# Maxima and denominators over the partitions by GpSimd, weighted sums copied out unscaled, two banks for the context's transposes

**Profiler page.** One profiled execution on the slowest core, in us unless ns is written; L12 is line 12 of the kernel. 1 busy time (PEld: TensorE's weight loads), 2 busy tenths in 40 slices (PEclk: granted clock), 3 DMA queues, 4 the chain that ended last, 5 costly groups with the idle time before them and its releaser, 6 DMA issues. The chain is left out here.

```text
span 1546.6 us, 19705 instructions
## 1 busy us (share of the span) xinstructions
PE 1442.0 (93%) x6882; PEld 1143.7 (74%) x6882; DVE 1072.9 (69%) x1532; ACT 724.2 (47%) x1252; POOL 345.9 (22%) x320
## 2 busy tenths in 40 slices
PE   6999999999999999999999999999999987887458
PEld 4677888888888888888888888888888865664233
DVE  5355676767676767676767676767776767774976
ACT  4344444444444444444354545444444435644645
POOL 3221212221212122222221222222122222232520
PEclk9999999999999999999999999999999999997668
DMA  6462341334143423342434243424331344793000
GB/s 228 171 243 90 113 146 59 109 106 146 59 123 110 136 65 110 113 143 69 131 122 132 77 123 119 133 72 135 123 120 56 105 155 156 273 244 83 0 1 28
DMA packets 143426, 182.78 MB, mean 118 GB/s; under 512 B 12488, under 2 KB 82632, under 8 KB 143328
## 3 DMA queue, kind: packets, MB, share of 16 engines
q1 hardware_dynamic: 140640, 178.90, 36.2%
q0 software_dynamic: 2688, 2.62, 1.1%
HBM read 147.40 MB, written 36.70 MB: 119 GB/s over the span
## 5 line engine op out<-in xcount | busy, mean ns | idle before, releaser
L688 DVE TENSOR_TENSOR p_lo<-scores,p_hi 128x512 fp32r<-128x512 f32 (+1 forms) x208 | 272.0, 1308 | 275.4 <-ACT p_hi L629 275.4
L761 POOL TENSOR_TENSOR acc<-scores,acc 128x512 f32<-128x512 f32 (+1 forms) x176 | 229.2, 1302 | 794.4 <-ACT scores L622 794.3
L98 PE MATMUL psum<-p_hi,nat_hi 128*128 128x512 f32 (+1 forms) x832 | 338.2, 406 | 11.5 <-DVE p_lo L688 9.8
L622 ACT ACTIVATE scores<-scores 128x512 f32<-128x512 f32 (+1 forms) x208 | 131.3, 631 | 454.2 <-DVE scores L681 454.2
L98 PE MATMUL psum<-aq_hi,ct_hi 128*128 128x512 f32 (+1 forms) x832 | 329.0, 395 | 0.0
L100 PE MATMUL psum<-p_hi,nat_lo 128*128 128x512 f32 (+1 forms) x832 | 327.6, 394 | 0.0
L99 PE MATMUL psum<-p_lo,nat_hi 128*128 128x512 f32 (+1 forms) x832 | 326.7, 393 | 0.0
L100 PE MATMUL psum<-aq_hi,ct_lo 128*128 128x512 f32 (+1 forms) x832 | 325.4, 391 | 0.0
L99 PE MATMUL psum<-aq_lo,ct_hi 128*128 128x512 f32 (+1 forms) x832 | 324.9, 390 | 0.0
L98 PEld LDWEIGHTS psum<-p_hi,nat_hi 128*128 128x128 f32 (+1 forms) x832 | 157.8, 190 | 45.5 <-DVE p_lo L688 14.2
L100 PEld LDWEIGHTS psum<-p_hi,nat_lo 128*128 128x128 f32 (+1 forms) x832 | 157.6, 189 | 34.9
(11 more groups left out here) (209 smaller groups left out, 1428.7 us busy)
## 6 DMA issues: line engine op xcount, KB each, us to landing
nat_raw<-in_ctx SPq DMA_DIRECT2D x192, 256.0 KB
rawt<-in_ctx SPq DMA_DIRECT2D x96, 256.0 KB
aq_raw<-in_L_ffn_w SPq DMA_DIRECT2D x64, 256.0 KB, 3.4
ctx_sums<-ostage SPq DMA_DIRECT2D x16, 1024.0 KB, 6.3
sums_raw<-ctx_sums SPq DMA_DIRECT2D x32, 512.0 KB, 7.1
absorbed_q<-stage SPq DMA_DIRECT2D x32, 448.0 KB, 3.1
aq_raw<-absorbed_q SPq DMA_DIRECT2D x56, 256.0 KB, 3.3
w_quantised<-w_out SPq DMA_DIRECT2D x32, 128.0 KB, 3.0
```

The source lines that it names most:

```text
L98: mm(out, wh, xh, start=first, stop=False)
L622: act.activation(scores[0:r, n % SCORES, :], scores[0:r, n % SCORES, :], ACT.Exp).then_inc(s_exp, 1)
L688: dve.tensor_tensor(p_lo[0:r, n % PTILES, :], scores[0:r, n % SCORES, :], p_hi[0:r, n % PTILES, :], ALU.subtract).then_inc(s_plo, 1)
L761: pool.tensor_tensor(acc[0:r, u % 2, :], scores[0:r, n % SCORES, :], before, ALU.add).then_inc(s_sum, 1)
```

**Old kernel.**

| | whole span | stretch 140 to 1330 us |
|---|---|---|
| length | 1546.6 us | 1190.0 us |
| TensorE matmul busy | 1442.0 us | 1172.46 us |
| VectorE busy | 1072.9 us | 847.03 us |
| ScalarE busy | 724.2 us | 547.61 us |
| GpSimd busy | 345.9 us | 248.97 us |
| TensorE clock granted, share of full | 0.965 | 0.99 |

**Reference program.**

```python
# x: (8, 64, 512), ctx_1024: (8, 1601, 512); 16 heads of 64
xn = _layernorm(x, ln_gamma, ln_beta)
q = (xn @ w_q).reshape(B, SQ, NUM_HEADS, DIM_HEAD)
k, v = jnp.split(context @ w_kv, 2, axis=-1)          # reshaped to heads
scores = jnp.einsum('bqhd,bkhd->bhqk', q * SCALE, k)
attn = jax.nn.softmax(scores, axis=-1)
out = jnp.einsum('bhqk,bkhd->bqhd', attn, v).reshape(B, SQ, INNER)
return (out @ w_out + b_out) * jnp.tanh(gate[0])
```

**Modification.** The maximum and the sum over the partitions are made by one GpSimd instruction each, on all 512 columns, in place of two sets of four transposes, a reduction, a repetition and a copy each. The maximum's instruction follows the running sum of tile 10 of the unit before (the last maximum is taken in that slot), the sum's that of tile 2 of the unit after. The weighted sums are copied out of PSUM unscaled, two banks by ScalarE and two by VectorE; VectorE inverts the denominators (512 columns on all partitions, in two halves) in slots 5 and 6 of the next unit, scales in slots 7 and 8, and the store follows. The score tiles have 19 buffers, not 17. The transposes of the context alternate between two banks. In the last part the first two pieces of the sums, not three, are split ahead of the last unit's sums; behind those two VectorE waits for the last denominators, inverts and scales, and then goes on with the pieces.

```diff
-SCORES = KT + LEAD
+SCORES = KT + LEAD + 2
...
-    MISC, TURN = 3, 2
+    turn = lambda m: banks[2 + m % 2]
...
+    def out_of_pv(eng, u, i):
+        eng.wait_ge(s_pv, KT * (u + 1))
         if u:
-            act.wait_ge(s_o, C * u)
-        act.activation(rec[:, :], banks[MISC], ACT.Copy).then_inc(s_rec, 1)
+            eng.wait_ge(s_st, 16 * u)
+        for c in (2 * i, 2 * i + 1):
+            ins = eng.tensor_copy(ostage[:, c, :], banks[4 + c]) if i else eng.activation(ostage[:, c, :], banks[4 + c], ACT.Copy)
+            ins.then_inc(s_raw[i], 1)
...
     def v_sub(dve, n):
-        r = kr(n % KT)
-        dve.wait_ge(s_mb_out, n // KT + 1)
+        u, r = n // KT, kr(n % KT)
+        dve.wait_ge(s_mb, u + 1)
...
+    def v_invert(dve, u, i):
+        dve.wait_ge(s_den, u + 1)
+        cols = slice(HALF // 2 * i, HALF // 2 * (i + 1))
+        dve.reciprocal(rec[:, cols], rec[:, cols]).then_inc(s_rec, 1)
+
+    def v_scale(dve, u, c):
+        if c == 0:
+            dve.wait_ge(s_rec, 2 * (u + 1))
+            for e in s_raw:
+                dve.wait_ge(e, 2 * (u + 1))
+        dve.tensor_tensor(ostage[:, c, :], ostage[:, c, :], rec[:, :], ALU.mult).then_inc(s_o, 1)
...
+    def g_max(pool, u):
+        pool.wait_ge(s_mx, (KT - 1) * (u + 1))
+        if u >= 2:
+            pool.wait_ge(s_sub, KT * (u - 1))
+        pool.partition_all_reduce(mb[:, u % 2, :], mx[:, u % 2, :], P, bass.bass_isa.ReduceOp.max).then_inc(s_mb, 1)
+
+    def g_den(pool, u):
+        pool.wait_ge(s_sum, (KT - 1) * (u + 1))
+        if u:
+            pool.wait_ge(s_o, C * u)
+        pool.partition_all_reduce(rec[:, :], acc[:, u % 2, :], P, bass.bass_isa.ReduceOp.add).then_inc(s_den, 1)
...
+    SCALE, MAX_AFTER, DEN_AFTER = 5, KT - 3, 2
...
-        if n % KT == 0 and 0 < n <= TILES:
-            t_max_rows(pe, n // KT - 1)
-        if g >= 0 and g % KT == KT - 1:
-            t_den_rows(pe, g // KT)
         if g >= 0:
             t_pv(pe, g)
-        if n % KT == 0 and 0 < n <= TILES:
-            t_max_cols(pe, n // KT - 1)
-        if g >= 0 and g % KT == KT - 1:
-            t_den_cols(pe, g // KT)
...
-    EARLY = 3
+    EARLY = 2
...
         for n in range(EARLY):
             piece_low(dve, n)
-        dve_slot(dve, TILES)
+        out_of_pv(dve, UNITS - 1, 1)
+        for i in range(2):
+            v_invert(dve, UNITS - 1, i)
+        for c in range(C):
+            v_scale(dve, UNITS - 1, c)
...
             pro["pool"](pool)
+            g_max(pool, 0)
             for n in range(TILES):
-                if n % KT:
+                u, k = n // KT, n % KT
+                if k:
                     g_sum(pool, n)
+                if k == MAX_AFTER and u < UNITS - 1:
+                    g_max(pool, u + 1)
+                if (u and k == DEN_AFTER and u < UNITS - 1):
+                    g_den(pool, u - 1)
+                if k == 0 and u == UNITS - 1:
+                    g_den(pool, u - 1)
...
+            g_den(pool, UNITS - 1)
             cross_pool(pool)
```

More of the change, by code:

```diff
@@ L163, in build @@
                 ("ct_hi", [P, KT, C, P], F32R), ("ct_lo", [P, KT, C, P], F32R),
-                ("mx", [P, HALF], F32), ("mb", [P, HALF], F32),
+                ("mx", [P, 2, HALF], F32), ("mb", [P, 2, HALF], F32),
                 ("aq_raw", [P, 2, HALF], F32),
@@ L241, in prologue @@
         ("wk_second_hi", [P, HALF_J, D], F32R), ("wk_second_lo", [P, HALF_J, D], F32R)))
-    assert end <= mem.offset["ostage"]
-    stage = mem.put("stage", [P, RING, NB, 2, SQ], F32, at=mem.offset["ostage"])
+    stage = mem.put("stage", [P, RING, NB, 2, SQ], F32, at=end)
     half_bytes = C * HALF * 4
@@ L246, in prologue @@
     wka_lo = mem.put("wk_first_lo", [P, HALF_J, D], F32R, at=mem.offset["aq_lo"] + half_bytes)
-    wk_raw_a = mem.put("wk_raw_first", [P, C, HW], F32, at=mem.offset["ostage"] + (RING - 2) * NB * 2 * SQ * 4)
+    wk_raw_a = mem.put("wk_raw_first", [P, C, HW], F32, at=end + (RING - 2) * NB * 2 * SQ * 4)
     gb = M["gb"]
@@ L531, in attention @@
     s_sc, s_out = sem("scores_done"), sem("scores_copied")
-    s_mx, s_mt, s_mrep = sem("max_step"), sem("max_transposed"), sem("max_repeated")
-    s_mcol, s_mb, s_mb_out = sem("max_column"), sem("max_broadcast"), sem("max_broadcast_copied")
+    s_mx, s_mb = sem("max_step"), sem("max_over_keys_ready")
     s_sub, s_exp, s_phi, s_plo = sem("shifted"), sem("exp_done"), sem("p_hi_ready"), sem("p_lo_ready")
     s_sum = sem("sum_step")
-    s_dt, s_dcol, s_drec, s_drep = sem("sum_transposed"), sem("sum_column"), sem("sum_inverted"), sem("sum_repeated")
-    s_db, s_rec = sem("sum_broadcast"), sem("inverse_copied")
+    s_den, s_rec = sem("sum_over_keys_ready"), sem("sum_inverted")
     s_nhi, s_nlo = sem("nat_hi_ready"), sem("nat_lo_ready")
@@ L541, in attention @@
     s_pv, s_o, s_st = sem("pv_tile_done"), sem("sums_scaled"), sem("sums_stored")
+    s_raw = [sem("sums_copied_act"), sem("sums_copied_dve")]
     ctx_dram = A["ctx_1024"]
-    MISC, TURN = 3, 2
+    turn = lambda m: banks[2 + m % 2]
+    turn_chunks = lambda m: turn(m).rearrange("p (c n) -> p c n", c=C)
     def load_rawt(sp, m):
@@ L599, in a_ct @@
             act.wait_ge(s_sc, 2 * KT * (b - 1) + KT + k + 1)
-        act.activation(ct_hi[:, k, :, 0:r], banks[TURN].rearrange("p (c n) -> p c n", c=C)[:, :, 0:r],
+        act.activation(ct_hi[:, k, :, 0:r], turn_chunks(m)[:, :, 0:r],
                        ACT.Copy).then_inc(s_ct_hi, 1)
@@ L611, in a_scores @@
         act.activation(scores[0:r, n % SCORES, :], banks[n % 2][0:r, :], ACT.Copy).then_inc(s_out, 1)
[L613 to L617, removed]
     def a_exp(act, n):
@@ L642, in a_aq @@
         act.activation(aq_hi[:, (v + 1) % 2, i, :], aq_raw[:, q % 2, :], ACT.Copy).then_inc(s_aq_hi, 1)
-    def a_rec(act, u):
-        act.wait_ge(s_db, u + 1)
+    def out_of_pv(eng, u, i):
+        eng.wait_ge(s_pv, KT * (u + 1))
         if u:
-            act.wait_ge(s_o, C * u)
-        act.activation(rec[:, :], banks[MISC], ACT.Copy).then_inc(s_rec, 1)
+            eng.wait_ge(s_st, 16 * u)
+        for c in (2 * i, 2 * i + 1):
+            ins = eng.tensor_copy(ostage[:, c, :], banks[4 + c]) if i else eng.activation(ostage[:, c, :], banks[4 + c], ACT.Copy)
+            ins.then_inc(s_raw[i], 1)
     def v_ct(dve, m):
@@ L654, in v_ct @@
         dve.wait_ge(s_ct_hi, m + 1)
-        dve.tensor_tensor(ct_lo[:, k, :, 0:r], banks[TURN].rearrange("p (c n) -> p c n", c=C)[:, :, 0:r],
+        dve.tensor_tensor(ct_lo[:, k, :, 0:r], turn_chunks(m)[:, :, 0:r],
                           ct_hi[:, k, :, 0:r], ALU.subtract).then_inc(s_ct_lo, 1)
@@ L662, in v_max @@
         if k == 1:
-            if u:
-                dve.wait_ge(s_mb, u)
+            if u >= 2:
+                dve.wait_ge(s_mb, u - 1)
             before = scores[:, (n - 1) % SCORES, :]
@@ L667, in v_max @@
             dve.wait_ge(s_mx, (KT - 1) * u + k - 1)
[L668 to L676, removed]
+            before = mx[0:r, u % 2, :]
+        dve.tensor_tensor(mx[0:r, u % 2, :], scores[0:r, n % SCORES, :], before, ALU.max).then_inc(s_mx, 1)
     def v_sub(dve, n):
-        r = kr(n % KT)
-        dve.wait_ge(s_mb_out, n // KT + 1)
-        dve.tensor_tensor(scores[0:r, n % SCORES, :], scores[0:r, n % SCORES, :], mb[0:r, :], ALU.subtract).then_inc(s_sub, 1)
+        u, r = n // KT, kr(n % KT)
+        dve.wait_ge(s_mb, u + 1)
+        dve.tensor_tensor(scores[0:r, n % SCORES, :], scores[0:r, n % SCORES, :], mb[0:r, u % 2, :], ALU.subtract).then_inc(s_sub, 1)
     def v_plo(dve, n):
@@ L755, in g_sum @@
             if u >= 2:
-                pool.wait_ge(s_db, u - 1)
+                pool.wait_ge(s_den, u - 1)
             before = scores[:, (n - 1) % SCORES, :]
@@ L767, in t_tr @@
         pe.wait_ge(s_rawt[m % RAWT], 16 * (m // RAWT + 1))
-        if m:
-            pe.wait_ge(s_ct_lo, m)
+        if m >= 2:
+            pe.wait_ge(s_ct_lo, m - 1)
         for c in range(C):
-            ins = pe.transpose(banks[TURN][:, c * P:c * P + r], rawt[0:r, m % RAWT, c * P:(c + 1) * P], ident[0:r, 0:r])
+            ins = pe.transpose(turn(m)[:, c * P:c * P + r], rawt[0:r, m % RAWT, c * P:(c + 1) * P], ident[0:r, 0:r])
         ins.then_inc(s_tr, 1)
@@ L788, in t_scores @@
         ins.then_inc(s_sc, 1)
[L790 to L817, removed]
     def t_pv(pe, n):
@@ L825, in t_pv @@
             if k == 0 and u:
-                pe.wait_ge(s_o, C * (u - 1) + c + 1)
+                pe.wait_ge(s_raw[c // 2], 2 * (u - 1) + c % 2 + 1)
             w = slice(c * P, (c + 1) * P)
@@ L854, in pe_slot @@
             pro["absorb"](pe, m)
-        if n % KT == 0 and 0 < n <= TILES:
-            t_max_rows(pe, n // KT - 1)
-        if g >= 0 and g % KT == KT - 1:
-            t_den_rows(pe, g // KT)
         if g >= 0:
             t_pv(pe, g)
-        if n % KT == 0 and 0 < n <= TILES:
-            t_max_cols(pe, n // KT - 1)
-        if g >= 0 and g % KT == KT - 1:
-            t_den_cols(pe, g // KT)
     def act_slot(act, g):
```

(37 more changed lines are left out.)

**Outcome.** The edit hardly moved the run time (-0.37%).

The changed kernel took 1542.19 us as the median of 13 runs (1539.51 to 1543.6), the kernel before, beside it on the same chips, 1547.35 us (1542.94 to 1550.37). The ratio of the runs taken side by side is 0.9963, with a 95% interval of 0.9953 to 0.9972. That is 0.37% or 5.7 us faster (the two medians alone are 5.2 us apart), where 0.87% had been forecast.

The account below looks back on a forecast made before the run. TensorE was taken to bound the stretch from 140 to 1330 us. From 1545 us, 28 for transposes and 6 for gaps came off, 8 for maximum waits and 13 at the end were added: 1532 us, range 1512 to 1615.

Parts of the forecast that it names:

- stays below its slots: VectorE in every unit: gains the inversions, a few us a unit, yet still fits its slots; no cost in the sum.
- The 8 us charged for waits on the maximum: From the last maximum to the next unit's first shift: GpSimd's latency outlasts the slots, adding 8 us over 15 units.
- TensorE bounds the whole stretch: From 140 to 1330 us TensorE sets the pace, busy 1172 of 1190 us, gaps of some 16 us.
- The price of a set of transposes: On TensorE, a set of four transposes costs about 0.44 us, with the slower start of the matmuls behind it.
- The total of 28 us: On TensorE, removing 64 sets of four transposes saves 28 us.
- a few us: VectorE's added inversions per unit, bounded only from below by a small reciprocal of 0.18 us.
- The all-reduce of 512 columns: On GpSimd, assumed to take about 10 us, 15 with the change between instruction kinds ahead; no row showed it.
- The strongest way to the slower side: All-reduce takes 16 us or more, each unit's first shift waits another 5 to 6: about 1615 us; slower overall 0.42.
- The gaps of the change of code: On GpSimd, changing between all-reduce and ordinary instructions costs perhaps 4 to 5 us before and 7 after.
- The end, 13 us: At the end TensorE stands some 13 us while VectorE awaits the last all-reduce, inverts and scales before splitting the third piece.
- The gaps of 6 us that should close: TensorE's gaps behind the scaled and inverted sums, and part of those before p_lo, should go: 6 us saved.

**Why the change gave 5.7 us where 13 were forecast.**

The step that failed is that VectorE "stays below its slots": what the change adds to VectorE stood in the sum as nothing, and TensorE was taken to set the pace after the change as before it.

The main cause of the outcome is VectorE in the second half of the cross attention. The change takes 64 sets of four transposes off TensorE, and in the first half that is worth what was reckoned: the four units 4 to 7 of the 16, taken from one score copy of ScalarE to the same one four units on, fell from 303.94 to 296.31 us. In the four units 10 to 13, where VectorE also quantises weights, they stayed at 303.52 us (303.81 before). Before the change VectorE had 218.0 us of work there and 69.8 us of waits for the high part of p, 287.8 us in all, 16 us less than the stretch. The change shortened TensorE's side by some 8 us and took VectorE to 239.5 us of work, which with 64 us of that wait fills the 303.5 us. With the inversions alone left out, those four units took 295.53 us and the kernel was 15.5 us faster; with GpSimd's second all-reduce of a unit, that of the sums, left out, 295.72 us and 15.2 us; with half of the quantising left out, 293.83 us (295.59 by TensorE's own matmuls) and 12.5 us. Each touches VectorE only, directly or by what GpSimd does to it, and none changed units 4 to 7 by more than 0.8 us. From unit 8 to the last score copy the first two of these kernels were 12.6 and 13.3 us shorter than the changed one.

That the miss is no larger is in part luck. The 8 us charged for waits on the maximum did not come. Without them the forecast would have been 21 us faster and the miss 15 us, about what either of the first two kernels gave back.

Point by point:

- That TensorE bounds the whole stretch, read from 1172 busy us of 1190. Right for the kernel before, and wrong for the second half of the one after: it says nothing of how close the second engine is. VectorE was 71% busy, and that looks like room. But its instructions run in order, and in every slot (the turn of one tile) it stands at least 1.22 us for ScalarE's high part of p; over the units 10 to 13 that was 69.8 us of 303.8, and it is no room for new work behind it in this order. With the 218.0 us of work that makes 287.8 us, 95%. Whether another order could use these waits was not tried.
- The price of a set of transposes, 0.44 us. Right: with 64 sets put back into the changed kernel (transposes of context tiles made twice) the units 4 to 7 lost 0.41 us a set. The total of 28 us was mis-sized, since in the second half they were worth next to nothing: with the sets put back the units 10 to 13 took 302.56 us, no more than the 303.52 without them, and the whole test cost 14.2 us, half of 28.
- That VectorE "stays below its slots". Wrong, and this is the term that the sum lacked: in the units 10 to 13 VectorE's work grew by 21.5 us. Inverting 512 columns takes 2 x 1.74 us a unit, 13.9 us of it; the forecast had only a reciprocal over four columns of 0.18 us to go by and left it at "a few us". And GpSimd's second all-reduce brings the running sums out late and back to back, which stretched nat_lo (the low part of a context tile) from 0.68 to 1.77 us and the quantising step from 0.48 to 1.52 us where they met them. With the second all-reduce left out the same two instructions had means of 696 and 475 ns, and VectorE's work in the four units fell from 239.5 to 228.1 us. Not all went that way: the low part of p, beside which a running sum lay in nearly every slot before, fell from 68.4 to 54.4 us in these units. The Trainium skill, in "SBUF — State Buffer" under "SBUF: two separate sides", calls the port pair that VectorE and GpSimd share an exclusive lock, held for a whole instruction while the other one blocks, where VectorE's instruction has two SBUF inputs or runs in a two-port mode. The trace agrees for nat_lo, which has two such inputs; the low part of the transposed context, one of whose inputs is in PSUM, never took more than 0.68 us beside a running sum.
- The all-reduce of 512 columns, assumed at 10 us, 15 with the change of code ahead of it (GpSimd's idle time between an all-reduce and an ordinary tensor instruction), and 8 us charged for waits on the maximum. Mis-sized: it takes 1.94 us for a maximum, 7.7 with the change of code ahead of it, inside the 11 to 12 us that the order leaves, and VectorE stood 0.0 us before the first shift. The strongest way to the slower side, 1615 us by a slow all-reduce, did not come: the all-reduce took a fifth of what was assumed, and the loss came from the same engine by another path. The gaps of the change of code, forecast at 4 to 5 us ahead and 7 behind, were 5.8 and 7.1 here. The Trainium skill, "GPSIMD Engine Reference" under "2.1 Instruction dispatch", gives about 6 us for the first call of a piece of GpSimd code that has just been loaded; the 5.8 us ahead of the all-reduce agree, the 7.1 behind it are more.
- The end, 13 us for VectorE waiting on the last all-reduce before it splits the third piece. Right: TensorE waits 11.9 us before the third of the 32 pieces of stored sums, and the pieces took 9.6 us longer than before. With the last unit's all-reduce, inversion and scaling left out the kernel was 10.5 us faster and the wait 0.8 us. The last all-reduce had 11.2 us of issue ahead of it instead of 5.8; why is open, and was not tried.
- The gaps of 6 us that should close. The 4.1 us of waits for the inverted and the scaled sums went, but as much and more came back: TensorE's waits for the low part of p grew from 9.8 to 26.7 us. Of these, 20.7 us lie behind the last scores, where TensorE has only the weighted sums to do; before, 9.7 us for the low part of p and those 4.1 us lay there. The stretch from the last score copy to the first piece grew by 3.4 us. That part was not isolated. The wait for the low part of p behind the last scores was 16.9 to 19.9 us in all six kernels of the experiments, so neither the inversions, nor the second all-reduce, nor the quantising makes most of it.
- The second bank for the transposes, which the sum left out, is worth 3.1 us, with 2 us of uncertainty: with one bank in the changed kernel TensorE waited 11.0 us for the transposed context in place of 1.3, and less for the low part of p, 18.9 in place of 26.7.

What remains open is how the two removals add up: the kernel without the second-half loss and without the last unit's wait was not run.

**What to carry to other kernels.**

When work is moved off the busiest engine, work out for each kind of slot how long the loop of the next engine is, its waits inside the loop included; a busy share hides those waits (here 71% busy was 95% of the loop), and a stage with extra work (here four weight pieces a unit) is judged by itself. Work that moves to GpSimd can cost VectorE too, by what piles up behind a change of GpSimd's code and then runs beside VectorE's instructions. And before such a result is put at the very end of a stage, look what stands behind it in the waiting engine's order: here the splits of further pieces, five of which VectorE did in a row within 5.8 us as soon as it was free, and which did not need the result.

**What the runs showed of the hardware.**

- An all-reduce over 128 partitions of 512 fp32 columns takes 1.94 us for a maximum and 3.3 us for a sum, against 0.41 us for two columns: the columns cost little. What costs is the change of code between it and an ordinary tensor instruction, every time: 5.7 to 6.6 us ahead of it and 6.8 to 8.6 us behind it, except for one of 11.2 and one of 10.9 us.
- VectorE's reciprocal of 256 columns takes 1.74 us, 6.8 ns a column, where its subtraction of 512 columns takes 0.68 us. Its reciprocal takes 0.18 us for 4 columns and 0.25 us for 16: time goes by the columns, so inverting a row that is repeated on all partitions costs 512 columns where four on each partition had cost 0.18 us.
- Taking either of two quite different loads off the second engine, the inversions or what the second all-reduce did to it, gave the same 15 us (15.5 and 15.2), as the first engine takes over once its own 295.5 us for four units are reached; both together were not run.
